# Quantised weights loaded as raw integers and converted on VectorE, and a PSUM eviction cut in two

**Profiler page.** How to read it: one execution, slowest core, us unless ns; L and a number is a source line. 1 busy time by engine, 2 the same in 40 slices (tenths; PEclk the granted TensorE clock), 3 DMA queues, 4 the chain that set the end, 5 groups by cost and what they waited for, 6 DMA issues and landing times.

```text
span 3404.6 us, 31169 instructions; the slowest of 8 cores (3379.2 to 3404.6 us)
## 1 busy us (share of the span) xinstructions
PE 2119.1 (62%) x11083; PEld 971.9 (29%) x11268; DVE 1242.0 (36%) x1724; ACT 874.1 (26%) x1162; POOL 64.7 (2%) x126
## 2 busy tenths in 40 slices
PE   1666665555676566746684668477657764676385
PEld 0322322223232233323232333233323332233132
DVE  1455554434333333334315331433343334224414
ACT  0212222224311431133213311333133223322321
POOL 1000000000000000000000000000000000000000
PEclk9888887766889678967796779778877877898698
DMA  9676664000122212221132014212221212230242
GB/s 177 167 197 198 195 202 107 7 7 4 31 69 71 65 32 53 74 77 24 37 99 77 10 33 116 74 28 56 67 85 28 80 44 84 53 78 25 74 107 66
DMA packets 171884, 262.17 MB, mean 77 GB/s; under 512 B 40659, under 2 KB 114387, under 8 KB 169684
## 3 DMA queue, kind: packets, MB, share of 16 engines
q1 hardware_dynamic: 154164, 201.38, 21.3%
q0 software_dynamic: 17568, 58.79, 7.6%
HBM read 251.82 MB, written 33.55 MB: 84 GB/s over the span
## 4 chain that ended last, share of the span: by engine, by line
PE 50%; DVE 19%; ACT 11%; DMA 9%; issue 8%; another core or an unknown queue 2%; DVEq 1%; ACTq 0%; SPq 0%; POOL 0%; POOLq 0%
PE PS L510 13%; PE PS L528 12%; PE PS L323 8%; PE PS L675 5%; PE PS L775 4%; DMA w1d<-wsl_a 3%; DVE z_sb L539 3%; DMA s1b<-fc1sb 2%; ACT h_fm L468 2%; DMA out<-out_s 2%; DVE st_m L747 2%; PE PS L742 1%; DMA w1d<-wsl_b 1%; PE PS L372 1%
## 5 line engine op out<-in xcount | busy, mean ns | idle before, releaser
L528 PE MATMUL PS<-w2r_a,y_fm 128*128 128x512 bf16 x978 | 272.1, 421 | 216.5 <-DVE z_sb L539 107.8
L323 PE MATMUL PS<-wqkv,x_fma 128*128 128x512 bf16 x1496 | 367.6, 403 | 19.5 <-DVE ksr_f L377 17.2
L675 PE MATMUL PS<-wqkv,x_fma 128*128 128x512 bf16 x505 | 179.0, 532 | 297.3 <-ACT x_fma L295 263.0
L539 DVE TENSOR_TENSOR z_sb<-PS,z_sb 128x1024 f32<-128x1024 f32 x96 | 117.5, 1224 | 537.9 <-PE PS L528 513.8
L516 ACT ACTIVATE y_fm<-PS,b_s 128x512 bf16<-128x512 f32 x256 | 175.9, 687 | 513.3 <-PE PS L510 495.0
L510 PE MATMUL PS<-h_fm,w1r_a 128*128 128x512 bf16 x1000 | 255.0, 412 | 60.9 <-ACT y_fm L516 36.3
L528 PE MATMUL PS<-w2r_b,y_fm 128*128 128x512 bf16 x1014 | 255.5, 396 | 0.5
L510 PE MATMUL PS<-h_fm,w1r_b 128*128 128x512 bf16 x1002 | 228.8, 384 | 7.9 <-DVE st_m L747 3.2
L323 PEld LDWEIGHTS PS<-wqkv,x_fma 128*128 128x128 bf16 x1536 | 155.8, 102 | 231.6 <-issue 73.5
L528 PEld LDWEIGHTS PS<-w2r_a,y_fm 128*128 128x128 bf16 x1024 | 99.7, 105 | 377.0 <-issue 301.3
L331 ACT ACTIVATE t<-PS 128x1024 bf16<-128x1024 f32 x64 | 65.5, 1024 | 453.7 <-DVE khat L339 249.9
(11 more groups left out here) (141 smaller groups left out, 2432.6 us busy)
## 6 DMA issues: line engine op xcount, KB each, us to landing
w2r_a<-w2d SPq DMA_DIRECT2D x32, 1024.0 KB, 5.7
w2r_b<-w2d SPq DMA_DIRECT2D x32, 1024.0 KB, 7.5
s1b<-fc1sb SPq DMA_DIRECT2D x8, 2048.0 KB, 10.3
s2b<-fc2sb SPq DMA_DIRECT2D x32, 512.0 KB, 5.2
out<-out_s SPq DMA_DIRECT2D x32, 512.0 KB, 3.0
g1a<-fc1q POOLq DMA_DIRECT2D x4, 2048.0 KB, 12.0
g2a<-fc2q POOLq DMA_DIRECT2D x16, 512.0 KB, 5.7
g2b<-fc2q POOLq DMA_DIRECT2D x16, 512.0 KB, 8.4
```

The source lines that it names most:

```text
L323: op("tensor", lambda e, d=d, s=s, xfm=xfm: e.matmul(PS[g][:, 512 * s:512 * s + 512], xfm[:, 128 * d:128 * d + 128], wqkv[:, 3072 * d + D ...
L528: op("tensor", lambda e, m=m, s=s, rbuf=rbuf: e.matmul(PS0[:, 1024 + 512 * s:1536 + 512 * s], y_fm[:, 512 * (m % 8) + 128 * t: 512 * (m % ...
L539: op("vector", lambda e, t=t: e.tensor_tensor(out=z_sb[:, D * t:D * t + D], in0=PS0[:, 1024:2048], in1=z_sb[:, D * t:D * t + D], op=ALU.ad ...
L675: op("tensor", lambda e, d=d, s=s: e.matmul(PS1[:, 512 * s:512 * s + 512], x_fma[:, 128 * d:128 * d + 128], wqkv[:, 3072 * d + 512 * s: 30 ...
```

**Starting point.**

| what | value |
|---|---|
| median time, 2 runs | 3409.96 us (3408.0 to 3411.93) |
| profiled execution: its own time | 3406.17 us |
| its span, slowest core | 3404.6 us |
| spans of the 8 cores | 3379.2 to 3404.6 us |
| TensorE busy | 2119.1 us (62%) |
| VectorE busy | 1242.0 us (36%) |
| ScalarE busy | 874.1 us (26%) |
| VectorE busy from 300 to 500 us (in the prefix) | 105.48 of 200 us |
| TensorE busy in the same stretch | 135.04 of 200 us |
| mean busy share of the DMA engines in it | 0.67, at 200 GB/s |
| granted TensorE clock of the core, mean | 0.813 |

**Task.**

```python
def step(carry, qkv):                       # linear attention, token by token
    kv_sum = kv_sum + einsum('bhd,bhe->bhde', k_i, v_i); k_sum = k_sum + k_i
    out_i = einsum('bhd,bhde->bhe', q_i, kv_sum) / (sum(q_i * k_sum) + EPS)
x = layernorm(x + attn(x, Wq, Wk, Wv) @ Wo.T)

def _dequant(q, scales, g):                 # g = 128
    return ((q.astype(float32) - 128.0).reshape(K//g, g, N) * scales[:, None, :]).reshape(K, N)
w1 = _dequant(fc1_q, fc1_scales, 128)       # 1024 x 4096
w2 = _dequant(fc2_q, fc2_scales, 128)       # 4096 x 1024
x = layernorm(x + 0.5 * (silu(layernorm(x) @ w1 + fc1_bias) @ w2 + fc2_bias))
```

**Change tried.** The int32 codes were loaded by GpSimd's DMA queue straight into float32 tiles. Now SyncE issues loads into int32 tiles of their own (one for w1's codes, two in turn for w2's), and VectorE copies them to the float32 tiles in pieces of 128 x 512: eight in every fourth chunk, and two in every chunk. These copies stand at the head of the chunk in VectorE's order; the loads stand in SyncE's order behind the stores of the chunk before. Separately, the eviction of the two z_sb banks of an fc2 item becomes two operations of 512 columns, each of which names its own bank alone.

```diff
+        g1raw = G("g1raw", [128, F], I32)
+        g2raw_a = G("g2raw_a", [128, D], I32)
+        g2raw_b = G("g2raw_b", [128, D], I32)
...
-                            op("vector", lambda e, t=t: e.tensor_tensor(
-                                out=z_sb[:, D * t:D * t + D], in0=PS0[:, 1024:2048],
-                                in1=z_sb[:, D * t:D * t + D], op=ALU.add),
-                               reads=["p0c", "p0d", "z_sb"], writes=["z_sb"])
+                        for s in range(2):
+                            if q == 0:
...
+                            else:
+                                op("vector", lambda e, t=t, s=s: e.tensor_tensor(
+                                    out=z_sb[:, D * t + 512 * s:D * t + 512 * s + 512],
+                                    in0=PS0[:, 1024 + 512 * s:1536 + 512 * s],
+                                    in1=z_sb[:, D * t + 512 * s:D * t + 512 * s + 512], op=ALU.add),
+                                   reads=[bank(0, 2 + s), "z_sb"], writes=["z_sb"])
...
             if c % 4 == 0:
                 gr, gn = (g1a, "g1a") if gq % 2 == 0 else (g1b, "g1b")
-                op("gpsimd", lambda e, gr=gr, gq=gq: e.dma_start(
-                    out=gr[:], in_=fc1q_h.ap()[128 * gq:128 * gq + 128, :]),
-                   dma=True, writes=[gn])
+                op("sync", lambda e, gq=gq: e.dma_start(
+                    out=g1raw[:], in_=fc1q_h.ap()[128 * gq:128 * gq + 128, :]),
+                   dma=True, writes=["g1raw"])
+                for sl8 in range(8):
+                    op("vector", lambda e, sl8=sl8, gr=gr: e.tensor_copy(
+                        out=gr[:, 512 * sl8:512 * sl8 + 512], in_=g1raw[:, 512 * sl8:512 * sl8 + 512]),
+                       reads=["g1raw"], writes=[gn])
                 op("sync", lambda e, gq=gq: e.dma_start(out=s1b[:], in_=fc1sb_h.ap()[gq, :, :]),
                    dma=True, writes=["s1b"])
-            op("gpsimd", lambda e, g2r=g2r, c=c: e.dma_start(
-                out=g2r[:], in_=fc2q_h.ap()[128 * c:128 * c + 128, :]),
-               dma=True, writes=[g2n])
+            g2w, g2wn = (g2raw_a, "g2raw_a") if c % 2 == 0 else (g2raw_b, "g2raw_b")
+            op("sync", lambda e, g2w=g2w, c=c: e.dma_start(
+                out=g2w[:], in_=fc2q_h.ap()[128 * c:128 * c + 128, :]),
+               dma=True, writes=[g2wn])
+            for sl2 in range(2):
+                op("vector", lambda e, sl2=sl2, g2r=g2r, g2w=g2w: e.tensor_copy(
+                    out=g2r[:, 512 * sl2:512 * sl2 + 512], in_=g2w[:, 512 * sl2:512 * sl2 + 512]),
+                   reads=[g2wn], writes=[g2n])
```

More of the change, by code:

```diff
@@ L533, in fc2_item @@
                                    reads=["y_fm", rname], writes=[bank(0, 2 + s)])
[L534 to L538, removed]
-                            op("vector", lambda e, t=t: e.tensor_tensor(
-                                out=z_sb[:, D * t:D * t + D], in0=PS0[:, 1024:2048],
-                                in1=z_sb[:, D * t:D * t + D], op=ALU.add),
-                               reads=["p0c", "p0d", "z_sb"], writes=["z_sb"])
+                        for s in range(2):
+                            if q == 0:
+                                op("vector", lambda e, t=t, s=s: e.tensor_copy(
+                                    out=z_sb[:, D * t + 512 * s:D * t + 512 * s + 512],
+                                    in_=PS0[:, 1024 + 512 * s:1536 + 512 * s]),
+                                   reads=[bank(0, 2 + s)], writes=["z_sb"])
+                            else:
+                                op("vector", lambda e, t=t, s=s: e.tensor_tensor(
+                                    out=z_sb[:, D * t + 512 * s:D * t + 512 * s + 512],
+                                    in0=PS0[:, 1024 + 512 * s:1536 + 512 * s],
+                                    in1=z_sb[:, D * t + 512 * s:D * t + 512 * s + 512], op=ALU.add),
+                                   reads=[bank(0, 2 + s), "z_sb"], writes=["z_sb"])
                         if q == 3:
```

**Outcome.** The kernel now needs 4.7% more time.

| | before | after |
|---|---|---|
| median time | 3413.36 us (10 runs) | 3568.04 us (11 runs) |
| ratio after / before, 95% interval | | 1.0466 (1.0443 to 1.0489) |
| profiled execution: its own time, its span | 3406.17, 3404.6 us | 3565.47, 3563.9 us |
| spans of the cores, mean | 3388.4 us | 3550.8 us |
| end of the prefix, mean of the cores | 545.5 us | 706.7 us |

The change makes the kernel 4.66% slower, about 159 us. The end of the prefix is the start of the one memset of `z_sb`, the first operation behind it. It moved by 161.2 us and the rest by 1.2 us, so the loss lies in the prefix, and the split eviction behind it shows no effect that this comparison can tell from nothing.

The account below looks back on a forecast made before the run. VectorE and the DMAs it waits for were taken to bound the prefix. Per four chunks 28 us less 11 gave 17, in seven of eight groups +119 us; less 4 for the split, 3525 us was predicted, range 3460 to 3610.

Parts of the forecast that it names:

- Where the time goes: Prefix: SyncE issues code loads only behind the last w2 store, so VectorE idles for the landing in every chunk.
- Ordinary chunks: Prefix, three chunks of four: about 3 us more waiting and 1 us of copies in each.
- Fourth chunks: Prefix, every fourth chunk: 18 us landing, 1 us copies, old 10 us wait gone, 8 us no longer hidden: about 16 more.
- What comes back: Prefix, per four chunks: store wait falls from 7.6 to about 2.5 us, TensorE absorbs some delay; 11 us back.
- how many chunks pay: Prefix: net 17 us per four chunks, paid in seven of eight groups, +119 us.
- The split eviction: Behind the prefix: two pieces of 0.69 us replace one of 1.22 us; 4 of 108 us waited given back.
- The strongest way to the other side: Loads land before VectorE needs them, TensorE hides the rest, lost store waits and earlier first matmul count: about 3370 us.

**Why the direction and the range were right, and which terms were off.**

**The main cause.** The kernel is 4.66% slower (3413 to 3568 us) because VectorE, at the head of every prefix chunk but the first, stands in order before a conversion whose load SyncE could issue only after the last store of the chunk before, and everything behind it, the x copies and the attention state that TensorE needs, stands with it. VectorE waited 182.7 us for codes in the prefix, where it had waited for none, and the prefix ended 161.2 us later. It takes both, the late load and its early reader. With the loads late but the conversions moved behind the eviction of v, late in VectorE's chunk, the kernel was 0.87% slower than before. With the conversions at the head but the loads issued from GpSimd, which is not held up by the stores, it was 0.68% slower. With late loads and no conversions at all it was 0.61% slower, and when a copy of 64 columns of each fresh code tile was added at the head of its chunks, which waits for the load and does next to no work, it was 3.98% slower. So of the 4.66%, about 0.6 are late loads first read late in the chunk (21 us), 3.4 are the wait at the head (115 us, with the small copies in it), and 0.7 are the work of the conversions (23 us). Each is the difference of two ratios, times 3410 us, and the intervals leave about 0.5 points open in each. The ends of the prefix, from one profiled execution each, give 17, 115 and 29 us.

**Where the time goes: the step held.** The forecast said that SyncE issues a code load only behind the last w2 store and that VectorE idles for its landing in every chunk. In the trace the load of `g1raw` is issued at 313.43 us, right behind the store issued at 313.05, and VectorE waited 182.7 us for codes in the prefix. The Trainium skill, page "DMA: Bandwidth & Descriptors", section "Anatomy of one DMA — SWDGE (gpsimd) path", says that the DMA engines wait on no semaphores and that a wait happens on the issuing sequencer before dispatch. By that rule a load behind a waiting store in program order is late although it depends on nothing, and the trace agrees for SyncE: the store waited for the slice that VectorE finished at 312.9 us, and the load followed it.

**Ordinary chunks: right, a little low.** Three chunks of four load w2's codes alone. The forecast was 4 us each, 3 of waiting and 1 of copies. Measured were about 4.3 us of waiting (68.5 us in 16 chunks for `g2raw_b`) and 0.96 us for the two copies. Counted from one khat operation, VectorE's last of a chunk, to the next, as a mean over seven groups of four chunks, the first and the third chunk of a group grew by 4.7 and 4.8 us, and the second shrank by 0.9, since a long store wait in it went away.

**Fourth chunks: the landing right, what it adds too high.** Every fourth chunk loads w1's codes and scales as well. The forecast was 18 us until the last of 4.5 MB lands, then 1 us of copies. One such chunk took 17.8 us from the issue of `g1raw` at 313.43 to the end of the conversions at 331.2. The order of the queue set it: the 512 KB of w2's codes, alone about 4 us, needed 15.8 us behind `g1raw` and `s1b`. The forecast then took off 10 us for the old wait for `s1b` and added 8 for work that no longer hides under it, 16 in all. Measured from khat to khat, such a chunk grew by 11.5 us, from 17.1 to 28.6. In the one looked at, only 5.5 us of work stood between the conversions and the first slice.

**What comes back, and how many chunks pay: the terms that were mis-sized.** The forecast gave back 11 us per four chunks: 5 for a shorter store wait, and 6 for delay that TensorE absorbs. The store waits fell from 147.9 to 105.1 us, 5.4 us per group, so this half was right. Of absorption the trace shows less: VectorE's waits for TensorE fell by 18.6 us apart from the first, 2.3 us per group. A group of four chunks grew by 20.0 us (59.8 to 79.9), where the forecast had 28 less 11, or 17. That the fourth chunk was forecast 4.5 us too high and the absorption too high as well is luck: the two errors nearly cancel. The seven groups that the forecast counted paid 140 us and not 119. It put at nothing what lies outside them: the last three chunks, which grew by 13.9 us, and the start, where the first chunk came 7.7 us later because SyncE's code loads now run beside the first weight loads. With the same loads issued by GpSimd the first chunk began where it had before (67.4 and 68.2 us). So the loads cost 161 us in the trace, where 119 were forecast.

**The copies' own cost is not their busy time.** They are 54.9 us of VectorE, and without them, the waits being kept by copies of 64 columns, the kernel gained 23 us (29 by the end of the prefix). Fourth chunks gained only 0.6 of their 5.1 us (28.6 and 28.0 us from khat to khat), since there they run while another load is still landing.

**The split eviction: right that it is worth little.** Forecast were 4 us gained. The kernel before with nothing but the split took 0.9964 of its time (0.9923 to 1.0006), so a gain is not shown. TensorE's wait for the z_sb eviction in its largest group fell from 107.8 to 91.8 us in the changed kernel, while the part behind the prefix kept its length (2842.9 and 2844.1 us).

**The strongest way to the other side** was that the loads would land before VectorE gets to them and that the shorter store waits would count, at 3370 us. The store waits did shrink, and the loads did not land in time. When they did, from GpSimd's queue, the store waits came back (163.4 us). Both hold only in the ordinary chunks of the kernel without conversions, where three of them took 37.6 us together and 42.7 before; its fourth chunks took 6.6 us more than before and its start 7.6, and no run has both in every chunk.

**What to carry to other kernels.**

Before a load changes its issuing engine, look at what stands before it in that engine's program order: a load that depended on nothing was here as late as the store in front of it, issued 0.4 us behind it. Put the first reader of a load late in its engine's order, behind all work that does not need it, or issue the load from an engine whose order reaches it earlier; here either alone took back four fifths of the loss or more. Where an engine can read the raw type itself, a conversion pass isn't needed: the dequantisation from int32 tiles took as long as from float32 ones.

**What the runs showed of the hardware.**

- VectorE's dequantisation of 128x512 took the same time from int32 as from float32. Groups of the kernel without conversions, by shape, and of the kernel before:

```profile
L624 DVE SCALAR_TENSOR_TENSOR wsl_b<-g1raw,s1b 128x512 bf16<-128x512 int32 x32 | 21.6, 675 | 0.0
```

```profile
L617 DVE SCALAR_TENSOR_TENSOR wsl_b<-g1a,s1b 128x512 bf16<-128x512 f32 x16 | 10.8, 676 | 0.0
```

  The Trainium skill, page "VectorE: DVE Perf Modes", section "Specifications", says that the engine computes in fp32 and converts integer operands; that the int32 tile can be an operand as it stands fits this, and the 675 and 676 ns show that the conversion adds no time in this operation. A plain copy of 128x512 from int32 to float32 between SBUF tiles took 427 to 430 ns, one of the same shape out of PSUM, from float32 to bfloat16, 691 ns in the kernel before.
- Most 128 KB stores of w1 slices took 2 to 3 us. On the chain of the kernel before, seven of them, one in four chunks, took 5.7 to 9.7 us, and 7.8 to 10.8 in the kernel in which GpSimd issues raw code loads, so with the conversion done by the DMA or without it. In both kernels each of the seven was issued 3.8 us after GpSimd issued a 2 MB load of w1's codes (before, for one, at 293.01 and 296.77 us; with raw loads, at 302.88 and 306.64). In the last group, in which no such load is left, the stores on the chain took 2 to 3 us. In the kernel after, where the code loads have landed before the stores begin, the longest wait for one was 3.7 us. That GpSimd's load is what the store met is read from this pattern. The Trainium skill, page "DMA: Bandwidth & Descriptors", section "Issuing engines are not separate DMA queues", says that the DMAs of all issuing engines run on the same 16 DMA engines and interleave, which fits.
- The longer idle times of TensorE came with a lower granted clock. From 200 to 300 us it was 0.86 of the upper level before and 0.69 after, as a mean of stretches at 2.4 and at 1.2 GHz (columns: stretch, its us, busy us of PE, PEld, DVE, ACT and POOL, granted clock, DMA share, GB/s). Kernel before:

```profile
200.00:300.00 100.00, 67.55 (x396) 29.97 (x402) 51.82 (x74) 21.74 (x21) 8.02 (x16) 0.86 0.69 198
```

  Kernel after:

```profile
200.00:300.00 100.00, 62.15 (x297) 24.27 (x295) 45.79 (x73) 16.91 (x17) 2.64 (x5) 0.69 0.50 141
```

  TensorE did a quarter fewer matmuls (396 and 297) in 8% less busy time. In the kernel after it ran nothing from 235 to 245 us, and the granted clock in this stretch went from the upper level (1.00 from 230 to 235) to the lower one (0.50 from 240 to 245). It is a consequence here and not the cause: in spite of the lower clock, VectorE's waits for TensorE behind the first one fell, from 52.3 to 33.7 us in the prefix, and the added time stands in its waits for loads and in its copies.
